# One pass over stored bfloat16 one-hots gives the row place and the result place in a mixture's routing

### Which function is being tuned?

```python
x = x + tanh(g_xattn[0]) * L0_xattn(layernorm(x), ctx, ...)
x = x + tanh(g_ffn[0])   * L0_ffn(layernorm(x), ...)
x = x + tanh(g_xattn[1]) * L1_xattn(layernorm(x), ctx, ...)
x = x + tanh(g_ffn[1])   * L1_ffn(layernorm(x), ...)

# L0_ffn; L1_ffn does the same with 8 experts, 2 chosen, biases and its own gating
weights, selected = top_k(softmax(x2d @ gate_w), 8)
weights = weights / sum(weights, axis=-1)
flat_sel = selected.reshape(-1)
sorted_sel = argsort(flat_sel)
sorted_inputs = take(x2d, sorted_sel // 8)        # rows gathered expert by expert
group_sizes = bincount(flat_sel, length=64)
inner = silu(ragged_dot(sorted_inputs, gate_k, group_sizes)) * ragged_dot(sorted_inputs, up_k, group_sizes)
out = ragged_dot(inner, down_k, group_sizes)
out = einsum('tke,tk->te', take(out, argsort(sorted_sel)), weights)
```

### Which lines change?

The one-hots of all 16 tiles are stored as bfloat16. `place_choices` and the second block's `place_results` are gone. `route` now adds to each rank the first block of the expert times 2048, multiplies the stored one-hots with that sum and reduces, once for each tile; the result holds the rank in its low 11 bits and the first block above them, and five operations over all tiles at once take both places out of it. This pass now stands behind the tables of the experts' blocks. The buffers of `route` are freed at its end, except `zeros` and `pad_at`.

```diff
-        hot = [sb(f"hot{n}", [P, K * E], F32) for n in range(2)]
+        hot = sb("hot", [P, NT * K * E], BF16)
+        picked = [sb(f"picked{n}", [P, K * E], F32) for n in range(2)]
...
-                    nc.vector.tensor_tensor(choice_view(hot[n][:, :]), k.iota[:, 0:E].unsqueeze(1).to_broadcast([P, K, E]),
+                    nc.vector.tensor_tensor(choice_view(hot[:, ds(t * K * E, K * E)]), k.iota[:, 0:E].unsqueeze(1).to_broadcast([P, K, E]),
                                             expert_at[:, ds(t * K, K)].unsqueeze(2).to_broadcast([P, K, E]),
                                             ALU.is_equal).then_inc(hot_ready, 1)
...
-                        nc.vector.tensor_reduce(chosen[:, ds(t * E, E)], hot[n][:, :].rearrange("p (c e) -> p e c", e=E),
+                        nc.vector.tensor_reduce(chosen[:, ds(t * E, E)], hot[:, ds(t * K * E, K * E)].rearrange("p (c e) -> p e c", e=E),
                                                 AX_X, ALU.add).then_inc(chosen_ready, 1)
...
-            dve.wait_ge(rank_made, 1)
-            dve.wait_ge(place_step, 1)
-            nc.vector.tensor_tensor(place[:, :].rearrange("p (t e) -> p t e", e=E),
-                                    bank_r[:, 0:NT * E].rearrange("p (t e) -> p t e", e=E),
-                                    region_at[:, :].unsqueeze(1).to_broadcast([P, NT, E]), ALU.add).then_inc(place_step, 1)
...
-            place_choices(nc, k, dve, mix, routed, place, mix.place, choice_step, place_ready, held)
...
-            nc.vector.tensor_scalar(result_region_at[:, :], bank_l[1][:, 0:E], float(BLK), None, ALU.mult).then_inc(result_step, 1)
+            nc.vector.tensor_scalar(first_block[:, :], bank_l[1][:, 0:E], float(RANKS), None, ALU.mult).then_inc(place_step, 1)
...
+            nc.vector.tensor_tensor(block_and_rank[:, :].rearrange("p (t e) -> p t e", e=E),
                                     bank_r[:, 0:NT * E].rearrange("p (t e) -> p t e", e=E),
+                                    first_block[:, :].unsqueeze(1).to_broadcast([P, NT, E]), ALU.add).then_inc(place_step, 1)
...
+            with dve.Fori(0, NT // 2) as m:
+                for n in range(2):
+                    t = 2 * m + n
+                    dve.wait_ge(picked_out, t + 1)
+                    nc.vector.tensor_tensor(choice_view(picked[n][:, :]), choice_view(hot[:, ds(t * K * E, K * E)]),
+                                            block_and_rank[:, ds(t * E, E)].unsqueeze(1).to_broadcast([P, K, E]),
+                                            ALU.mult).then_inc(picked_in, 1)
+                for n in range(2):
+                    t = 2 * m + n
+                    hold(dve, picked_in, t + 1, held)
+                    nc.vector.tensor_reduce(packed[:, ds(t * K, K)], choice_view(picked[n][:, :]), AX_X, ALU.add).then_inc(picked_out, 1)
+
+            dve.wait_ge(picked_out, NT + 2)
+            nc.vector.tensor_copy(packed_i[:, :], packed[:, :]).then_inc(choice_step, 1)
+            dve.wait_ge(choice_step, 1)
+            nc.vector.tensor_scalar(rank_i[:, :], packed_i[:, :], RANKS - 1, None, ALU.bitwise_and).then_inc(choice_step, 1)
+            nc.vector.tensor_scalar(packed[:, :], packed[:, :], float(BLK) / RANKS, None, ALU.mult).then_inc(choice_step, 1)
+            dve.wait_ge(choice_step, 3)
+            nc.vector.scalar_tensor_tensor(mix.place[:, :], expert_at[:, :], float(mix.region), rank_i[:, :],
+                                           ALU.mult, ALU.add).then_inc(choice_step, 1)
+            nc.vector.scalar_tensor_tensor(mix.result_place[:, :], rank_i[:, :], 1.0 - float(BLK) / RANKS, packed[:, :],
+                                           ALU.mult, ALU.add).then_inc(choice_step, 1)
...
-                    place_results(nc, k, k.mix0, "pr0", routed, stage, block)
...
-                place_results(nc, k, k.mix1, "pr1", routed, stage, block)
```

More of the change, by code:

```diff
@@ L40 @@
 IOTA = 256
+RANKS = 2048
 spent = []
@@ L373, in route @@
     with ExitStack() as stack:
-        sb, _, sem = stage_memory(nc, kept, tag)
-        _, ps, _ = stage_memory(nc, stack, tag)
+        kept_sb, _, sem = stage_memory(nc, kept, tag)
+        zeros = kept_sb("zeros", [P, H], mix.rows_type)
+        pad_at = kept_sb("pad_at", [1, mix.experts], I32)
+        sb, ps, _ = stage_memory(nc, stack, tag)
         E, K, R = mix.experts, mix.chosen, mix.rows_type
@@ L379, in route @@
         bias = sb("bias", [P, E], F32)
-        zeros = sb("zeros", [P, H], R)
         normed = [sb(f"normed{n}", [P, H], F32) for n in range(2)]
@@ L394, in route @@
         before = sb("before", [P, (NT + 1) * E], BF16)
[L395 to L399, removed]
+        region_at = sb("region_at", [1, E], F32)
+        block_and_rank = sb("block_and_rank", [P, NT * E], F32)
+        first_block = sb("first_block", [P, E], F32)
+        packed = sb("packed", [P, NT * K], F32)
+        packed_i = sb("packed_i", [P, NT * K], I32)
+        rank_i = sb("rank_i", [P, NT * K], I32)
         count = sb("count", [E, 1], F32)
@@ L410, in route @@
         row_of = sb("row_of", [E, NBK], F32)
-        pad_at = sb("pad_at", [1, E], I32)
         unused = sb("unused", [1, NBK], F32)
@@ L431, in route @@
         pads_ready, blank_cleared = sem("pads_ready"), sem("blank_cleared")
-        place_step, choice_step, place_ready = sem("place_step"), sem("choice_step"), sem("place_ready")
-        result_step = sem("result_step")
+        region_step, place_step, choice_step = sem("region_step"), sem("place_step"), sem("choice_step")
+        picked_in, picked_out = sem("picked_in"), sem("picked_out")
         held = sem("held")
@@ L521, in _ @@
             norm_scales_vector(dve, nc, k, var_ready, sqrt_ready, scale_step)
-            nc.vector.tensor_scalar(region_at[:, :], k.iota[:, 0:E], float(mix.region), None, ALU.mult).then_inc(place_step, 1)
+            nc.vector.tensor_scalar(region_at[:, :], k.iota[0:1, 0:E], float(mix.region), None, ALU.mult).then_inc(region_step, 1)
             dve.sem_inc(logits_kept, 2)
@@ L593, in _ @@
                                     inverse[:, :].unsqueeze(2).to_broadcast([P, NT, K]), ALU.mult).then_inc(weight_step, 1)
-            dve.wait_ge(rank_made, 1)
-            dve.wait_ge(place_step, 1)
-            nc.vector.tensor_tensor(place[:, :].rearrange("p (t e) -> p t e", e=E),
-                                    bank_r[:, 0:NT * E].rearrange("p (t e) -> p t e", e=E),
-                                    region_at[:, :].unsqueeze(1).to_broadcast([P, NT, E]), ALU.add).then_inc(place_step, 1)
-            dve.wait_ge(place_step, 2)
-            routed = Routed()
-            routed.hot, routed.expert_at, routed.place_f = hot, expert_at, place_f
-            place_choices(nc, k, dve, mix, routed, place, mix.place, choice_step, place_ready, held)
             dve.wait_ge(count_made, 2)
             nc.vector.tensor_copy(count[:, :], bank_c[0:E, 0:1]).then_inc(count_step, 1)
-            nc.vector.tensor_tensor(pad_at[:, :], bank_d[0:1, 0:E], region_at[0:1, :], ALU.add).then_inc(pads_ready, 1)
+            dve.wait_ge(region_step, 1)
+            nc.vector.tensor_tensor(pad_at[:, :], bank_d[0:1, 0:E], region_at[:, :], ALU.add).then_inc(pads_ready, 1)
             dve.wait_ge(count_step, 1)
@@ L618, in _ @@
             nc.vector.tensor_scalar(last_end[:, :], bank_d[0:1, E - 1:E], 1.0, None, ALU.mult).then_inc(table_step, 1)
-            nc.vector.tensor_scalar(result_region_at[:, :], bank_l[1][:, 0:E], float(BLK), None, ALU.mult).then_inc(result_step, 1)
-            dve.wait_ge(result_step, 1)
-            nc.vector.tensor_tensor(result_place[:, :].rearrange("p (t e) -> p t e", e=E),
+            nc.vector.tensor_scalar(first_block[:, :], bank_l[1][:, 0:E], float(RANKS), None, ALU.mult).then_inc(place_step, 1)
+            dve.wait_ge(rank_made, 1)
+            dve.wait_ge(place_step, 1)
+            nc.vector.tensor_tensor(block_and_rank[:, :].rearrange("p (t e) -> p t e", e=E),
                                     bank_r[:, 0:NT * E].rearrange("p (t e) -> p t e", e=E),
-                                    result_region_at[:, :].unsqueeze(1).to_broadcast([P, NT, E]), ALU.add).then_inc(result_step, 1)
+                                    first_block[:, :].unsqueeze(1).to_broadcast([P, NT, E]), ALU.add).then_inc(place_step, 1)
             dve.wait_ge(span_step, 1)
@@ L646, in _ @@
             nc.vector.tensor_tensor(mix.rows_at[:, :], unused[:, :], bank_d[0:1, 0:NBK], ALU.add).then_inc(table_step, 1)
+            dve.wait_ge(place_step, 2)
+            dve.sem_inc(picked_out, 2)
+            with dve.Fori(0, NT // 2) as m:
[9 more added lines that the diff above has]
+                    nc.vector.tensor_reduce(packed[:, ds(t * K, K)], choice_view(picked[n][:, :]), AX_X, ALU.add).then_inc(picked_out, 1)
@@ L648, in route @@
+            nc.vector.scalar_tensor_tensor(mix.result_place[:, :], rank_i[:, :], 1.0 - float(BLK) / RANKS, packed[:, :],
```

(6 more changed lines are left out.)

### Where does the old version spend its time?

One profiled execution on the slowest core, in us unless ns is written; L12 is line 12 of the kernel. 1 busy time (PEld: TensorE's weight loads), 2 busy tenths in 40 slices (PEclk: granted clock), 3 DMA queues, 4 the chain that ended last, 5 costly groups with the idle time before them and its releaser, 6 DMA issues. The chain is left out here.

```text
span 2527.2 us, 39585 instructions
## 1 busy us (share of the span) xinstructions
PE 1739.2 (69%) x7810; PEld 894.5 (35%) x7811; DVE 1443.0 (57%) x3293; ACT 797.5 (32%) x1673; POOL 567.8 (22%) x752
## 2 busy tenths in 40 slices
PE   2876047388888643165499898989681299999990
PEld 1436013255555443132023232323261144444440
DVE  3438425777777667654568777878354033333335
ACT  2321013277777632221055555555010011111100
POOL 0021377433230177500001111111013300000005
PEclk9985568699999966688589999999765599999995
DMA  3022366399996499813656666663202723241106
GB/s 104 0 41 39 125 234 245 103 255 247 247 241 168 154 392 398 339 45 73 83 69 86 84 85 84 85 85 53 77 17 104 314 69 112 108 170 50 45 26 199
DMA packets 230073, 344.63 MB, mean 136 GB/s; under 512 B 32732, under 2 KB 169500, under 8 KB 225820
## 3 DMA queue, kind: packets, MB, share of 16 engines
q1 hardware_dynamic: 145980, 189.81, 29.6%
q0 software_dynamic: 51200, 123.77, 18.4%
q10 hardware_dynamic: 32832, 30.42, 3.6%
HBM read 251.30 MB, written 126.22 MB: 149 GB/s over the span
## 5 line engine op out<-in xcount | busy, mean ns | idle before, releaser
L1707 DVE TENSOR_REDUCE xa_top<-xa_bank_u 128x1 f32<-128x512 f32 x568 | 368.0, 687 | 134.1 <-PE xa_bank_u L1567 124.1
L1683 ACT ACTIVATE xa_p<-xa_bank_s 128x1024 f32<-128x1024 f32 x264 | 258.8, 1022 | 303.4 <-PE xa_bank_s L1587 303.4
L1567 PE MATMUL xa_bank_u<-xa_ks,xa_qs 96*128 96x512 bf16 x568 | 230.7, 424 | 80.1 <-DMA xa_ks<-xa_of_head_wide 45.1
L2027 PE MATMUL ex_bank_h<-ex_w,ex_xT 128*128 x640 | 284.0, 597 | 0.0
L724 POOL DMA_INDIRECT mix_sorted<-rows,kept_mix_place x160 | 176.0, 1100 | 143.5 <-POOLq L373 56.8
L890 PE MATMUL ex_bank_gu<-wide_gate_up,ex_xT 128*128 x768 | 158.9, 330 | 46.0 <-issue 30.6
L1556 POOL DMA_DIRECT2D attendedT<-xa_attended x128 | 62.5, 488 | 519.6 <-DVE xa_attended L1743 510.0
L2106 DVE TENSOR_TENSOR ex_glu<-ex_bank_h,ex_bias 128x512 f32<-128x512 f32 x40 | 27.7, 692 | 255.4 <-PE ex_bank_h L2027 255.4
L1587 PE MATMUL xa_bank_s<-xa_qs,xa_ks 120*128 120x512 bf16 x528 | 170.8, 413 | 1.1 <-ACT xa_p L1683 1.1
L1058 POOL DMA_INDIRECT cb_got<-mix_results,kept_mix_result_place x128 | 138.3, 1080 | 142.1 <-POOLq L787 103.4
L2027 PEld LDWEIGHTS ex_bank_h<-ex_w,ex_xT 128*128 128x128 f32 x640 | 119.6, 192 | 135.6 <-issue 135.6
(11 more groups left out here) (259 smaller groups left out, 2895.8 us busy)
## 6 DMA issues: line engine op xcount, KB each, us to landing
ex_xs<-mix_sorted SPq DMA_DIRECT2D x192, 128.0 KB, 5.7
mix_results<-ex_ys ACTq DMA_DIRECT2D x192, 128.0 KB, 5.6
tw_raw<-in_L_ffn_w_dram SPq DMA_DIRECT2D x10, 2048.0 KB, 26.5
w1T<-tw_w1T SPq DMA_DIRECT2D x8, 2048.0 KB, 16.6
ex_w<-w1T POOLq DMA_DIRECT2D x8, 2048.0 KB, 9.0
xa_qs<-query_parts SPq DMA_DIRECT2D x108, 128.0 KB, 5.1
xa_ks<-key_parts SPq DMA_DIRECT2D x108, 128.0 KB, 8.6
wide_gate_up<-in_L_ffn_gate_proj_dram POOLq DMA_DIRECT2D x64, 192.0 KB, 5.3
```

Of the source, the lines that this page charges most:

```text
L1567: nc.tensor.matmul(bank_u[u % 2][:, :], qs[0:PART_ROWS, at + j * P:at + (j + 1) * P], ks[0:PART_ROWS, at:at + S], start=True, stop=True).t ...
L1683: nc.scalar.activation(p[half * QUAD + j][:, n * 2 * S:(n + 1) * 2 * S], bank_s[n][:, :], ACT.Exp).then_inc(exp_ready, 1)
L1707: nc.vector.tensor_reduce(top[:, j * HG + h:j * HG + h + 1], bank_u[u % 2][:, :], AX_X, ALU.max).then_inc(unit_used, 1)
L2027: mm = nc.tensor.matmul(bank_h[n % 2][:, half * I1:(half + 1) * I1], xT[n % 2][:, c * P:(c + 1) * P], w1[:, ds(slot * UP + c * W + half * ...
```

### How long did it take before?

| | before |
|---|---|
| time, median of 3 runs | 2520.49 us (2514.4 to 2521.43) |
| the profiled execution's own time | 2528.94 us |
| span of the profiled execution | 2527.2 us |
| instructions | 39585 |
| VectorE busy (DVE) | 1443.0 us, 57% |
| TensorE busy (PE) | 1739.2 us, 69% |
| GpSimd busy (POOL) | 567.8 us, 22% |
| mean granted clock of TensorE | 0.839 of full speed |

### Faster or slower?

Faster: a run takes 1.2% less time than it did.

| | before | after |
|---|---|---|
| median of 4 runs each | 2517.44 us (2513.96 to 2521.43) | 2487.87 us (2479.33 to 2494.75) |
| ratio, 95% interval | | 0.988 (0.9843 to 0.9917) |
| profiled execution's own time | 2528.94 us | 2494.75 us |
| its span | 2527.2 us | 2492.5 us |
| instructions | 39585 | 39161 |

The kernel is 29.6 us faster by the medians; the two profiled executions, 11 and 7 us above those medians, differ by 34.7 us of span. Run again beside a median of 2523.48 us for the kernel before, the unchanged kernel after took 2488.82 us, ratio 0.9864 (0.9827 to 0.99).

A forecast was written before the change was run, and what follows sets the result against it. It took VectorE as the bound in both routes and its second pass holding up GpSimd's sends in layer 0's second block. 9.7 + 2.5 + 17 = 29 us off 2520.5 gave 2491 us, 8 in 10 between 2480 and 2505.

The forecast's parts named there:

- Layer 0's route: In layer 0's route, dropping 8 pairs of compares at 1.2 us from VectorE's pass would save 9.7 us.
- the small operations cancelling: In layer 0's route, one addition over all ranks goes and some four small operations come, about cancelling.
- bfloat16 worth nothing: In the new pass, bfloat16 one-hots are read beside a 32-bit operand, so products and reductions keep their old length.
- Layer 0's second block: Without VectorE's second pass holding up GpSimd, the sends there would take 1.28 us each and end near 454.5, 17 us earlier.
- slow for another reason: Case for layer 0's second block: sends slow from, say, full DMA queues; it shrinks by about nothing, time near 2508 us.
- Layer 1: Its route drops 8 pairs of 0.40 us compares, about 2.5 us less; its second block, outlasted by 32 sends, gains nothing.
- The clock: Rival: TensorE's granted clock falls below mean 0.839 in attention or experts, losing some 45 us, 2536 us; slower overall 0.02.

### Why was the prediction right, and where its reasons were not?

**The outcome.** The prediction was 2491 us, faster; measured were 2487.87 us, 29.6 us below the kernel before, where 29 were forecast. The main cause is that VectorE no longer makes the places twice. The second pass stood last in VectorE's queue in layer 0's second block and kept the experts waiting; that block became 17.5 us shorter, of 29.9 us found in the stages. Putting that pass back alone made the block 14.6 us longer again and moved the experts' start from 452.0 to 467.2 us. The first pass, which reads stored one-hots in place of making them, made the routes shorter by 10.1 us in layer 0 and 2.3 in layer 1; putting its compare back alone returned 9.5 and 2.6 us.

**Layer 0's route: right.** The forecast was 9.7 us from 8 pairs of compares at 1.2 us, with the small operations cancelling. The stage went from 100.2 to 90.1 us. With the compare put back alone 9.5 us of it returned. The second addition over all ranks that went (1.23 us) pays for the five small operations that came, 1.15 us together.

**bfloat16 worth nothing: right.** A pair of products took 1.28 us after and 1.29 with 32-bit one-hots, and that kernel took 2487.01 us. The other operand and the output are 32-bit. By the Trainium skill, "VectorE: DVE Perf Modes", section "What auto-detection actually checks", an operation of two inputs gets double rate only if every tensor is 16-bit; the trace agrees, with 1.28 and 1.29 us. The type only halves the space of the stored one-hots.

**Layer 0's second block: right in size (17 us forecast, 17.5 measured), half right in its reason.** The step said that the pass held GpSimd's sends up, and that the block would shrink by about nothing if they were slow for another reason. The sends are indeed slowed by the pass: with reductions alone in it, as long on VectorE, the sends kept their 0.97 us, and with two-input operations alone they took 1.50. But that slowness was worth little. With reductions alone, sends at full pace and done at 443.5 us, the experts still began at 467.2, where they begin at 452.0 without any second pass. VectorE's own 29 us were the limit. How much the slow sends cost can be read from the gap between an engine's end and the experts' first matmul. Where the sends end the block it is 8.7 us (443.3 to 452.0), where VectorE does it is 5.95 (461.26 to 467.21, with the pass put back); the rows of the last sends have still to land, 2.7 us from their issue by the median. In the kernel before it was 8.55 us from the end of the sends (471.06 to 479.61), so they ended the block, and VectorE alone, done at 471.67, would have let the experts begin at 477.6: the hold-up cost 2.0 us by this reading.

So of 17.6 us, counted from the first send to the first matmul (195.4 before, 177.8 after), 14.6 are VectorE's queue, 2.0 the hold-up, and 1.0 is neither: keys and values ended 158.4 us after the first send before and 157.5 after. With the compare alone put back into the route they ended at 158.4 too, so this goes with the longer route; why was not found.

The forecast of this block came out right because the sends ended the block both before (with VectorE, by its reading) and after, and ran at 0.97 us once the pass was gone; that VectorE alone would have held the experts nearly as long did not enter its sum.

**Layer 1: right.** 2.5 us were forecast for its route and 2.3 came; its second block, bound by the sends and their landing, stayed (67.3 and 67.5 us).

**The clock: the rival did not come.** In the long stages the granted clock was 0.98, 0.70, 0.87 and 0.93 before and 0.97, 0.70, 0.87 and 0.93 after. The mean rose from 0.839 to 0.845; some 30 us with a clock near 0.50 and TensorE almost idle that went would make 0.004 of that.

**What stays open.** By medians, the kernel with the pass put back (2509.15 us) and that with the compare put back (2508.35 us) are each about 20 us slower than the kernel after (2487.87 and, again, 2488.82), where their traced stages account for 14.6 and about 12.7. The two add to more than the whole. The traced executions of the kernel after were 6 to 7 us above its medians, those of the other two within 3 us of theirs. What goes with it is the mean granted clock: the four runs of the kernel after took 2494.75, 2490.02, 2485.72 and 2479.33 us at 0.845, 0.846, 0.850 and 0.851, while the kernel with the pass put back ran at 0.841 to 0.846 and that with the compare at 0.840 to 0.843. Since each kernel was traced in one execution, that after in two, in which stage the clock differed, and whether the change had a part in it, is not shown; the runs also stood on different chips. Nor was it found why sends are slowest beside the mixture of two-input operations and reductions.

### What carries over to other kernels?

Before work is taken off an engine, write down for each engine when the next block could begin if that engine alone had to end, the gap behind its last work included; the gain is the distance from the latest to the one that is latest afterwards. Here the second pass was 29 us of VectorE's work but only 14.6 us of time, since without it the experts still waited for GpSimd's sends: VectorE's end at 431.6 and its gap of 5.95 us would have let them begin at 437.6, the sends at 452.0. A send that takes longer beside a busy engine is a sign of contention, not of what the contention costs: exchange the disturbing operations for harmless ones of the same length and see whether the end moves.

Values that are picked by the same one-hot can be packed into one number and picked once, if the sum stays exact; storing the one-hots cost no time here. Making them 16-bit brought none either, as the other operand stayed 32-bit.

### What did the runs show of the hardware?

An indirect DMA issued by GpSimd took 0.97 us beside 128x512 reductions on VectorE, 1.50 us beside back-to-back two-input operations on SBUF (the on-chip memory), and up to 3.29 us beside a loop of four two-input operations and two reductions, where mostly one send got through in each turn of 3.6 us. Two-input operations alone thus slowed it less than the mixture; why is open.

The Trainium skill, "SBUF — State Buffer", section "Who interferes with whom", says that a reduction never contends with GpSimd on trn2, which agrees with the 0.97 us. It also says that two SBUF inputs contend only with GpSimd's reads, and gives as an inference that writing DMA descriptors is therefore not disturbed by them. These sends, which take their offsets from SBUF, were disturbed: 1.50 and 3.29 us against 0.97; whether the reading of the offsets was what waited, no run here shows.
